# First-layer value products of an even quad deferred to run directly before those of the next odd quad

### What does this kernel compute?

```python
def _L0_attn_ref(x, Wqkv, Wo, bo):
    qkv = x @ Wqkv
    q, k, v = jnp.split(qkv, 3, axis=-1)          # each (8, 512, 16 heads, 16)
    q = apply_rope(q); k = apply_rope(k)
    q = q / jnp.sqrt(jnp.sum(q * q, -1, keepdims=True) + 1e-06)
    k = k / jnp.sqrt(jnp.sum(k * k, -1, keepdims=True) + 1e-06)
    attn = softmax(jnp.einsum('bthd,bshd->bhts', q, k) / 4)
    out = jnp.einsum('bhts,bshd->bthd', attn, v).reshape(b, t, d)
    return out @ Wo + bo

x = _layernorm(x + _L0_attn_ref(x, ...))
# second layer: x + msa(layernorm(x)), then x + moe(layernorm(x)), then _layernorm
...
```

### Which lines change?

`pv_quad` says which value quads TensorE takes in slot q of stage n. For a sequence of the first layer (`not second(b)`) an even quad is no longer taken in its own slot. It is taken in the next one, directly ahead of the odd quad. Second-layer sequences stay as they were, and so do all other tasks and all waits.

```diff
         def pv_quad(n, q):
 
-            projected, attended, finished = batches(n)
-            if q < 2:
-                return [] if finished is None else [(finished, QUADS - 2 + q)]
-            return [] if attended is None else [(attended, q - 2)]
+            _, attended, finished = batches(n)
+            b, at = (finished, QUADS - 2 + q) if q < 2 else (attended, q - 2)
+            if b is None:
+                return []
+            if not second(b):
+                return [(b, at - 1), (b, at)] if at % 2 else []
+            return [(b, at)]
```

### What did one profiled run look like?

One profiled execution on the slowest core, in us unless ns is written; L12 is line 12 of the kernel. 1 busy time (PEld: TensorE's weight loads), 2 busy tenths in 40 slices (PEclk: granted clock), 3 DMA queues, 4 the chain that ended last, 5 costly groups with the idle time before them and its releaser, 6 DMA issues. The chain is left out here.

```text
span 1339.3 us, 20871 instructions
## 1 busy us (share of the span) xinstructions
PE 1253.0 (94%) x7142; PEld 672.2 (50%) x7142; DVE 795.5 (59%) x1876; ACT 922.2 (69%) x1634; POOL 239.2 (18%) x182
## 2 busy tenths in 40 slices
PE   5699999999999999999999999999886899999996
PEld 2233343443443333343434443444234899999996
DVE  5235454554562778787878787878772554444442
ACT  1388788788787766676666676766653577777775
POOL 3212212212121000102020202011101122212211
PEclk8799999999999999999999999999998899999998
DMA  4254341331433122214131313122649121111110
GB/s 156 77 141 106 108 141 58 117 126 60 131 119 118 65 82 72 72 45 112 48 112 48 110 50 97 63 72 72 202 136 293 48 72 52 54 58 52 56 52 4
DMA packets 101086, 122.60 MB, mean 92 GB/s; under 512 B 7346, under 2 KB 86834, under 8 KB 100979
## 3 DMA queue, kind: packets, MB, share of 16 engines
q1 hardware_dynamic: 79302, 89.12, 21.6%
q10 hardware_dynamic: 17248, 19.27, 4.8%
q0 software_dynamic: 4432, 12.87, 3.2%
HBM read 46.89 MB, written 24.27 MB: 53 GB/s over the span
## 5 line engine op out<-in xcount | busy, mean ns | idle before, releaser
L757 ACT ACTIVATE w_space<-bank 128x512 f32<-128x512 f32 x1024 | 560.1, 607 | 262.8 <-PE bank L514 252.3
L973 DVE TENSOR_REDUCE negm<-bank 128x1 f32<-128x512 f32 x512 | 334.0, 684 | 102.3 <-PE bank L546 99.6
L514 PE MATMUL bank<-w_space 96*128 96x512 bf16 (+1 forms) x1024 | 354.0, 385 | 31.5 <-DMA w_space<-work_space 15.3
L531 PE MATMUL bank<-w_space 128*32 128x512 f32 x2048 | 273.4, 606 | 0.2 <-ACT w_space L766 0.2
L514 PEld LDWEIGHTS bank<-w_space 96*128 96x128 bf16 (+1 forms) x1024 | 93.5, 99 | 306.4 <-ACT w_space L757 214.7
L546 PE MATMUL bank<-w_space 96*128 96x512 bf16 x512 | 196.3, 383 | 8.7 <-DVE negm L973 2.4
L709 PE MATMUL bank<-w_space,work_space 128*128 x624 | 141.0, 379 | 0.0
L577 PE MATMUL bank<-work_space,wqkv_sb 128*128 128x512 f32 x256 | 125.0, 613 | 7.3 <-DMA wqkv_sb<-in_w_qkv_dram 6.2
L709 PEld LDWEIGHTS bank<-w_space,work_space 128*128 128x128 f32 x624 | 115.6, 190 | 14.1
L1407 POOL TENSOR_TENSOR work_space<-w_space,work_space 128x1024 bf16<-128x1024 f32 x32 | 68.2, 2133 | 297.3 <-ACT work_space L808 176.6
L1456 POOL DMA_INDIRECT out_dram<-o_space,work_space x39 | 57.6, 1477 | 206.2 <-DVE o_space L1340 194.6
(11 more groups left out here) (162 smaller groups left out, 1388.0 us busy)
## 6 DMA issues: line engine op xcount, KB each, us to landing
w_space<-work_space SPq DMA_DIRECT2D x372, 128.0 KB
w_space<-in_w_dram SPq DMA_DIRECT2D x14, 1024.0 KB
work_space<-rows_dram SPq DMA_DIRECT2D x39, 256.5 KB, 2.6
work_space<-in_x_t_dram ACTq DMA_DIRECT2D x8, 512.0 KB, 3.9
work_space<-in_x_dram ACTq DMA_DIRECT2D x8, 512.0 KB
x_dram<-xo SPq DMA_DIRECT2D x16, 256.0 KB, 4.2
h_dram<-row_sb SPq DMA_DIRECT2D x16, 256.0 KB, 2.1
work_space<-h_dram ACTq DMA_DIRECT2D x8, 512.0 KB, 3.9
```

The source lines that it names most:

```text
L514: nc.tensor.matmul(bank[:, :], k_stack[0:rows, b % 2, HEADS_AT_ONCE * g + j, kt * P:(kt + 1) * P], q_stack[0:rows, b % 2, HEADS_AT_ONCE * ...
L531: last = nc.tensor.matmul(pv_bank[VW * j:VW * (j + 1), :], v_aug[:, 1 - b % 2, at:at + VW], probs[:, q % PROBS, j, :], start=(kt == 0), st ...
L757: nc.scalar.activation(probs[:, q % PROBS, j, :], st_bank(b, c)[0][:, :], ACT.Exp, scale=SCALE).then_inc(exps, 1)
L973: ve.tensor_reduce(negm[:, c % TT, c // TT:c // TT + 1], mx_ring.bank(b, (g, c))[:, :], axis=AX.X, op=ALU.max, negate=True).then_inc(mx_ri ...
```

### How long did it take before?

| | |
|---|---|
| median of 3 timed runs | 1337.35 us (1334.43, 1337.57, 1337.35) |
| profiled execution (its time by the profile is its span) | 1339.3 us |
| TensorE (PE) busy in it | 1253.0 us, 94% |
| ScalarE (ACT) busy | 922.2 us, 69% |
| VectorE (DVE) busy | 795.5 us, 59% |
| value products (L531, PE) | x2048 passes, 273.4 us busy, mean 606 ns |
| score products (L514, PE) | x1024, 354.0 us busy, mean 385 ns |
| exponentials (L757, ACT) | x1024, 560.1 us busy, mean 607 ns |

### What was predicted before the run?

TensorE was taken to bound the first layer: a 14 us ceiling, cut to 10.6 by dropping two of eight pairs, less 3.5 for bunched scores, left about 7 us saved, so 1330.5 us, range 1323 to 1338.

### What happened to the run time?

The kernel needs nearly the same time, 0.31% more.

The changed kernel takes 1340.01 us (median of 14 runs, 1336.53 to 1343.49) against 1335.64 us for the kernel before (14 runs, 1333.63 to 1339.26): ratio 1.0031, 95% interval 1.0019 to 1.0043, so it is slower by 2.5 to 5.7 us. The forecast was 1330.5.

The account below looks back on a forecast made before the run.

Parts of the forecast that it names:

- TensorE bounds the layer: First layer: TensorE is busy 65.69 of 67 us, ScalarE 52.55, so time saved on TensorE is on the path.
- each pair saves a switch from score products to value products and back: TensorE, first layer: entering the value products costs 0.09 us and leaving 0.13, so 0.22 us saved per pair of quads.
- The price of bunched scores: Even slots outside mid-stage: five or six scores run against four banks, about 0.07 us new wait per pair, 3.5 us.
- took off two pairs of eight: Middle of each stage: ScalarE sets the pace, so two of eight pairs gain nothing, leaving 10.6 of 14 us.
- Eight sequences give 64 pairs: First-layer attention: 64 pairs across eight sequences, at 0.22 us each, give a ceiling of 14 us, all on TensorE.
- The rival in the prediction: First-layer pairs: unspaced scores wait 0.4 us per pair for a bank, 12 us slower, 1349; chance 0.09 of over 0.3% slower.

### Why was the prediction wrong?

**The direction was wrong.** A gain of 7 us was forecast, to 1330.5; the changed kernel took 1340.01 us against 1335.64, ratio 1.0031 (1.0019 to 1.0043). The change takes two value quads of a first-layer sequence directly one after the other; such a pair is what is counted below. The main cause is the one stage in which the eighth and last sequence of the first layer is attended beside the second layer's first projection: from its first score product to the next sequence's first it took 58.22 us before and 63.16 after. With pairs in that sequence alone the kernel was slower by the ratio 1.0027 (1.0014 to 1.0039), with pairs in the seven others alone the ratio was 0.9988 (0.9974 to 1.0002).

**That TensorE bounds the layer and each pair saves a switch from score products to value products and back: right.** The prediction estimated 0.22 us per pair. One pair takes 1.86 us, two single quads and a second entry into the value products took 2.07; over a steady stage (those of sequences 2 to 6, which are alike) with its eight pairs the switches gave back about 1.9 us, 0.23 each. The Trainium skill, page "TensorEngine Tiling (Array Packing)", section "Key Properties", says that changing the tiling mode drains TensorE. The traces agree in that a gap stands at each such change: between the 96x128 score products and the four 128x32 strips it is 0.09 us on the way in and 0.13 on the way out.

**The price of bunched scores: too small.** This is the term that failed in the steady stages. The prediction charged 0.07 us per pair and took off two pairs of eight, so it kept 0.9 us per stage. The trace kept 0.46, as a steady stage went from 51.37 to 50.91 us. Its waits, which is what the start-to-start times of TensorE hold beyond streaming and switches, rose from 1.73 to 3.15 us. That is 1.4 of the 1.9 us saved, or 0.18 per pair. The timeline of the changed kernel, PE and ACT, at the wait that is new:

```profile
start us, us, engine line op out<-in xcount [idle before <-releaser]
...
314.81 0.60 ACT L760 ACTIVATE w_space<-bank 128x512 f32<-128x512 f32 x1 [1.07 <-PE bank L517]
315.05 1.03 PE L517 MATMUL bank<-w_space 96*128 96x512 bf16 x4
315.30 1.05 ACT L793 ACTIVATE work_space<-w_space 128x1024 f32<-128x1024 f32 x1
316.25 0.59 ACT L760 ACTIVATE w_space<-bank 128x512 f32<-128x512 f32 x1
316.72 0.60 ACT L842 ACTIVATE w_space<-bank 128x512 f32<-128x512 f32 x1
316.89 0.39 PE L517 MATMUL bank<-w_space 96*128 96x512 bf16 x1 [0.82 <-ACT w_space L760]
317.20 2.07 ACT L760 ACTIVATE w_space<-bank 128x512 f32<-128x512 f32 x4
317.21 1.92 PE L534 MATMUL bank<-w_space 128*32 128x512 f32 x16
```

The slot has no value quad any more and only a light transpose, so TensorE fills four banks in 0.9 us. ScalarE has, beside exponentials of 0.6 us, a square of 1.05 us and a copy of 0.60 in its queue just then. TensorE waits 0.82 us. The prediction set a score's 0.22 us against an exponential's 0.61 us and left ScalarE's other work out. Over a quarter of the waits shows no bracket: at three places the scores ahead of a pair were stretched by 0.2 us with nothing marked as idle, as the recorded 0.38 us of a product reach over the start of the next, 0.22 us behind, and cover so short a wait.

**"Eight sequences give 64 pairs", all alike: wrong, and this is the step that turned the sign.** The eighth was priced like the others. In its stage ScalarE also copies the projections for the second layer, the scores have three banks instead of four, and in the last six of its 16 slots VectorE reduces the row maxima of the second layer. There the pairs save their switches as well, and lose more:

- The pairs of the first eight quads alone added 2.48 us to the stage and made the kernel slower by the ratio 1.0026 (1.0013 to 1.0038). During a pair ScalarE sat idle 1.09 us for want of scores, where before it had waited 0.29 and 0.23; after it, exponentials and copies were late together. The third bank is only a part: on four banks these pairs still added 1.86 us, and TensorE then waited for the projection's bank, freed behind ScalarE's late copy.
- The pairs of the last eight quads alone added 1.29 us and the next stage gave 0.32 back; VectorE waited for products during the pair and TensorE for VectorE after it. The time of that kernel, 0.9992 (0.9975 to 1.0008), does not show a loss.
- The pairs of the seventh sequence took 0.35 us off this stage, as the last of them reaches into it.
- The rest, about 1.5 us, is a fall of TensorE's clock, which the traces of both kernels with all eight pairs of this sequence show. The windows of the changed kernel (first) and of the kernel with only the first eight quads paired, each the 8 us up to the same place in the program and the 3.6 us behind it:

```profile
424.20:432.20 8.00, 6.51 (x37) 2.72 (x40) 3.93 (x14) 6.29 (x14) 1.24 (x1) 1.00 0.31 99
432.20:435.80 3.60, 3.60 (x19) 0.89 (x12) 3.49 (x11) 1.29 (x4) 0.90 (x1) 0.53 0.51 158
```

```profile
425.30:433.30 8.00, 6.50 (x39) 2.72 (x43) 3.93 (x14) 6.29 (x14) 1.26 (x1) 1.00 0.32 100
433.30:436.90 3.60, 3.41 (x26) 1.28 (x19) 3.49 (x11) 2.83 (x7) 0.88 (x1) 1.00 0.51 157
```

(columns: window, its length, busy us and count of PE, weight load, VectorE, ScalarE and GpSimd, then granted clock, DMA share, GB/s.) In the changed kernel the clock went from its upper level (2.4 GHz) to its lower one (1.2 GHz) for nearly all of 3.6 us, a mean of 0.53, and one pair stretched from 1.86 to 3.2 us. TensorE had been busy 6.5 of the 8 us before it; in the kernel before it was busy 7.1 of 8 us at this place and the clock stayed up. But the other kernel shown here had the same 6.5 us and no fall. The kernel with pairs for the whole eighth sequence and no other had the fall too (6.51 us of 8 before it, then a mean of 0.53), though up to this place and beyond it holds the same program as the one without. So the same work met a fall in one execution and none in another. What decides between them is open, and how many of the timed runs have this fall is not known. Without it the stages of the changed kernel would add up to about +1.0 us instead of +2.5.

**ScalarE's pace sets what the steady pairs give and part of what the eighth's cost: shown.** With the exponentials of sequences 2 to 8 cut to half their columns (so that part of the result is left out) the same pairs made the kernel faster, 1321.83 us against 1327.13 with the same cut and no pairs. By the stages of the two traces that is 3.6 us; the rest goes with a lower clock in the runs without pairs, 0.980 in the mean against 0.982. A steady stage gained 1.14 us instead of 0.46, and the eighth lost 2.47 instead of 4.94. Not all of this last difference is ScalarE's. Up to the 41st score of the eighth the pairs added 1.20 us instead of 3.66, but about 1.5 of the 3.66 is the fall of the clock, which the trace with short exponentials does not have. Behind it they added 1.27 us in both cases: that part VectorE paces.

**The rival in the prediction was right on the sign, and not on the size.** It said that bunching costs more than the switch, 0.4 us per pair, 1349 in all; the prediction gave a chance of 0.09 to a kernel slower by over 0.3%. In the steady stages bunching costs 0.18 us per pair, less than the switch, and only in the eighth sequence more. The stages add up to about +2.5 us; the measured medians differ by 4.4, interval 2.5 to 5.7. What lies between is not settled. How often a run loses clock is one candidate: six of the 14 timed runs of the changed kernel had a mean granted clock of 0.978 or 0.979 and took 1340.7 to 1343.5 us, the eight at 0.981 to 0.983 took 1336.5 to 1340.9. For the timed runs of the kernel before that stand beside them the clock is not on record.

### What carries over to other kernels?

When TensorE feeds an engine that is itself about 80% busy through a few PSUM banks, work put between the products is not only a cost: it spaces them. Merging it into blocks longer than the banks filled at that moment last can starve the consumer first and then make TensorE wait. Price a reordering in each stage by itself, by laying both engines' queues side by side slot by slot (the consumer's other tasks included), above all in the stages at a layer's edge, where banks, tasks and engines differ; here one stage of eight undid the seven others. A change like this can be kept where it gains: pairs in the first seven sequences alone took 2.7 us off the stages, though the timed ratio of 0.9988 (0.9974 to 1.0002) was not clear of 1.

### What did the runs show of the hardware?

- Busy time hid the waits. In the 67 us from 335 us on TensorE was busy 64.64 us after the change, so it was idle 2.4, although a stage of 50.91 us held 3.15 us of waits and 1.8 of switches. The Trainium skill, page "Perfetto Trace Analysis", section "Identifying the Most-Contended Engine", says that the busy share of matmuls is not a good measure of how close TensorE is to its peak. The rows agree that it misleads: here part of the waits and the switches count as busy. Start-to-start times show what busy time does not.
- Stages repeat very exactly: five steady stages in a row took 51.37 us before and 50.91 after, and 50.90 in another kernel with the same order, so a difference of 0.1 us in a steady stage can be read from a single trace, while the kernel's time scatters over 7 us. That does not hold for every stage: the first took 49.19 us in one kernel and 48.19 in another with the same order of work there.
- Four scores in a row start 0.22 us apart. The Trainium skill, page "TensorE: Matmul & The Clock Gate", section "Wait — 56ns, not 53.3ns?", gives 215.7 ns for 512 columns at the upper clock; the trace agrees (0.216 per step of 512 bf16 columns).
- The clock can fall in one execution and not in another at the same place of the same program: 0.53 against 1.00 of the full clock over 3.6 us, both times behind 8 us in which TensorE was busy 6.5.
- An exponential of 128x256 from PSUM took 0.39 us and one of 128x512 took 0.61, so halving the columns took off only about a third of the time.
